# A mixture-of-experts layer in which each expert runs on the 512 rows it takes, not on all 2,048

### What is the reference?

```python
x = x + layernorm(hyena(layernorm(x)))                   # 2048 rows of 128
f = layernorm(x)
f = f + self_attention(layernorm(f) * g1 + be1)          # inside the second block
h = layernorm(f) * g2 + be2
logits = h @ wr                                          # 8 experts
probs = softmax(logits)
top1, top2 = the two largest, m1, m2 = one_hot(top1), one_hot(top2)
loc1 = cumsum(m1, axis=0) - 1
loc2 = cumsum(m2, axis=0) - 1 + m1.sum(0)
m1, m2 = m1 * (loc1 < 512), m2 * (loc2 < 512)            # C = 512 = 2048 / 4
t1, t2 = (probs * m1).sum(-1), (probs * m2).sum(-1)
t1, t2 = t1 / max(t1 + t2, eps), t2 / max(t1 + t2, eps)
buf = zeros(8, 512, 128)
buf[top1, loc1] = h ; buf[top2, loc2] = h                # rows over the limit are dropped
y = (relu(buf @ w1[e] + b1[e]) @ w2[e] + b2[e]) * 0.8    # 128 -> 512 -> 128
out = x + layernorm(f + t1 * y[top1, loc1] + t2 * y[top2, loc2])
```

### Which lines change?

Every expert works on 512 slots only. The normalized rows are stored to HBM. VectorE works out for each choice of a row the slot it has in its expert's list; 32 one-hot matrices of 128 x 128 and a matmul accumulated over them turn this into two lists over the 8 x 512 slots: which row to fetch, and where the result goes. GpSimd issues four indirect transfers of 128 rows for each expert to fetch, and four to scatter its results. TensorE transposes the fetched rows (four transposes for each expert) and the results back (four more); scale and shift of the norm are applied to the turned rows by ScalarE and VectorE. The scattered results of both choices are loaded at the end, multiplied by their gates and added. The area that they are scattered to is filled with zeros during attention, by eight transfers of 256 KB. All eight experts' split weights are held at once: those of six are loaded and split in the stage of attention's output, whose end the experts wait for. The products of an expert with a chunk, in three passes, stay what they were. The diff, its core:

```diff
+    c["c_slots"] = np.concatenate([np.tile(1 + r, (P, 1)), np.tile(1 + P * np.arange(N_SLOT_COL + 1), (P, 1)),
+                                   row.reshape(P, -1), np.tile(CAP * np.arange(NE), (P, 2)),
+                                   1 + 2 * L + r[:, None] + P * np.arange(N_SLOT_COL)], axis=1)
...
+            def clear(m):
+
+                if m == 0:
+                    sp.wait_ge(zero_ready, 1)
+                sp.dma_start(scr["back"][0:2 * L, :].rearrange("(m p r) d -> m p (r d)", m=8, p=P)[m], zero[:, :])\
+                  .then_inc(cleared, 16)
...
+            for e in range(2, NE):
+                ew.load(sp, a, e, raw[e], w_loaded[e])
+            sp.wait_ge(zn_ready, 1)
+            sp.wait_ge(zn_ready_act, 1)
+            sp.dma_start(scr["rows"].rearrange("(i p) d -> p i d", p=P), zn[:, :, :]).then_inc(ro.rows_stored, 16)
...
-            for n in (1, 3):
-                pool.wait_ge(hi_ready, n + 1)
-                pool.tensor_tensor(h_part["lo"][:, bank_cols(n)], h_T[:, bank_cols(n)],
-                                   h_part["hi"][:, bank_cols(n)].bitcast(F32), ALU.subtract)
+            for e in range(2, NE):
+                pool.wait_ge(w_hi_ready, e - 1)
+                ew.pool_lo(pool, e, raw[e])
...
+            def w_hi(e):
+                act.wait_ge(w_loaded[e], 32)
+                ew.scalar_hi(act, e, raw[e]).then_inc(w_hi_ready, 1)
...
+                sp.wait_ge(y_scattered[b], ROW_LOADS * (NE // 2))
+            for half in range(2):
+                t = slice(NT // 2 * half, NT // 2 * (half + 1))
+                for w in range(2):
+                    of = scr["back"][L * w:L * (w + 1), :].rearrange("(i p) d -> p i d", p=P)
+                    sp.dma_start(back[w][:, t, :], of[:, t, :]).then_inc(back_loaded[half], 16)
...
+            def fetch(e):
+
+                if e >= RING:
+                    pool.wait_ge(rows_turned, e - RING + 1)
+                for j in range(CHUNK):
+                    c = CHUNK * e + j
+                    pool.indirect_dma_start(rows[e % RING][:, j, :], None, scr["rows"][:, :],
+                                            bass.IndirectOffsetOnAxis(ap=source[:, c:c + 1], axis=0))\
+                        .then_inc(rows_loaded[e % RING], 16)
+
+            def scatter(e):
+
+                pool.wait_ge(y_rows_ready, e + 1)
+                for j in range(CHUNK):
+                    c = CHUNK * e + j
+                    pool.indirect_dma_start(scr["back"][:, :], bass.IndirectOffsetOnAxis(ap=target[:, c:c + 1], axis=0),
+                                            y_rows[e % 2][:, j, :], None).then_inc(y_scattered[e % 2], 16)
+
+            pool.wait_ge(ro.rows_stored, 16)
+            pool.wait_ge(source_ready, 1)
+            for e in range(RING - 1):
+                fetch(e)
+            pool.wait_ge(target_ready, 1)
+            for e in range(NE):
+                if e + RING - 1 < NE:
+                    fetch(e + RING - 1)
+                scatter(e)
...
+            def upper_rows(e):
+
+                act.wait_ge(rows_turned, e + 1)
+                if e >= 2:
+                    act.wait_ge(hid_mm, (e - 1) * FT)
+                act.activation(h_part[e % 2]["hi"][:, :], ps_t[:, :], ACT.Identity, bias=ro.be2[:, 0:1],
+                               scale=ro.g2[:, 0:1]).then_inc(h_hi_ready, 1)
...
+            def take_y(e):
+
+                act.wait_ge(y_mm, e + 1)
+                if e >= 2:
+                    act.wait_ge(y_turned, e - 1)
+                act.activation(y_T[e % 2][:, :], ps_y[:, e % 2, :], ACT.Identity, bias=ro.b2_T[:, e:e + 1])\
+                   .then_inc(y_T_ready, 1)
+
+            for e in range(NE):
+                upper_rows(e)
+                if e >= 2:
+                    take_y(e - 2)
+                hidden(e)
+            take_y(NE - 2)
+            take_y(NE - 1)
...
+            count = ps_b[:, 0:2 * NT * NE]
+            link(dve.scalar_tensor_tensor(out=flat(kept), in0=count, scalar=float(CAP),
                                           in1=flat(chosen), op0=ALU.is_le, op1=ALU.mult))
+            link(dve.tensor_tensor(place[:, :, :].rearrange("p (i w) e -> p i (w e)", w=2),
+                                   count.rearrange("p (i x) -> p i x", i=NT),
+                                   ro.first.rearrange("p (o x) -> p o x", o=1).to_broadcast([P, NT, 2 * NE]), ALU.add))
+            link(dve.tensor_tensor(place[:, :, :].rearrange("p c e -> p (c e)"),
+                                   place[:, :, :].rearrange("p c e -> p (c e)"), flat(kept), ALU.mult))
+            link(dve.tensor_reduce(slot[:, :], place[:, :, :], AX.X, ALU.add))
+            n = N_SLOT_COL
+            link(dve.tensor_tensor(over[:, :, :],
+                                   slot[:, :].rearrange("p (c o) -> p c o", o=1).to_broadcast([P, 2 * NT, n + 1]),
+                                   ro.bounds.rearrange("p (o j) -> p o j", o=1).to_broadcast([P, 2 * NT, n + 1]),
+                                   ALU.is_ge))
+            dve.tensor_tensor(column[:, :, :], over[:, :, 0:n], over[:, :, 1:n + 1], ALU.subtract)\
+               .then_inc(column_ready, 1)
+            link(dve.tensor_reduce(tens[:, :], over[:, :, 1:n + 1], AX.X, ALU.add))
+            link(dve.scalar_tensor_tensor(out=unit[:, :], in0=tens[:, :], scalar=-float(P), in1=slot[:, :],
+                                          op0=ALU.mult, op1=ALU.add))
+            for c in range(2 * NT):
+                dve.tensor_scalar(back[c % 2][:, c // 2, :], ro.iota, unit[:, c:c + 1], ro.row[:, c:c + 1],
+                                  ALU.is_equal, ALU.mult).then_inc(unit_ready, 1)
+
+            dve.wait_ge(list_mm, 1)
+            link(dve.tensor_copy(found[:, :], ps_t[:, 0:n]))
+            dve.scalar_tensor_tensor(out=empty[:, :], in0=found[:, :], scalar=0.5, in1=ro.spare, op0=ALU.is_lt, op1=ALU.mult)
+            link(dve.tensor_scalar(second_of[:, :], found[:, :], L + 0.5, -float(L), ALU.is_ge, ALU.mult))
+            link(dve.tensor_tensor(second_of[:, :], second_of[:, :], found[:, :], ALU.add))
+            dve.tensor_scalar(source[:, :], second_of[:, :], 1.0, 0.0, ALU.subtract, ALU.max).then_inc(source_ready, 1)
+            dve.scalar_tensor_tensor(out=target[:, :], in0=empty[:, :], scalar=-1.0, in1=found[:, :],
+                                     op0=ALU.add, op1=ALU.add).then_inc(target_ready, 1)
...
+            link(dve.tensor_tensor(gate[:, :, :], share[:, :, :],
+                                   total[:, :].rearrange("p (i o) -> p i o", o=1).to_broadcast([P, NT, 2]), ALU.mult))
+
+            def lower_rows(e):
+
+                dve.wait_ge(h_hi_ready, e + 1)
+                dve.tensor_scalar(full[:, :], ps_t[:, :], ro.g2[:, 0:1], ro.be2[:, 0:1], ALU.mult, ALU.add)\
+                   .then_inc(h_full_ready, 1)
+                dve.wait_ge(h_full_ready, e + 1)
+                dve.tensor_tensor(h_part[e % 2]["lo"][:, :], full[:, :], h_part[e % 2]["hi"][:, :].bitcast(F32),
+                                  ALU.subtract).then_inc(h_lo_ready, 1)
+
+            def lows(e):
+
+                for f in range(FT):
+                    dve.wait_ge(hi_ready, e * FT + f + 1)
+                    dve.tensor_tensor(hid_lo[e % 2][f][:, :], hid[f][:, :], hid_hi[e % 2][f][:, :].bitcast(F32),
+                                      ALU.subtract).then_inc(lo_ready, 1)
+
+            def take_rows(e):
+
+                dve.wait_ge(y_turned, e + 1)
+                if e >= 2:
+                    dve.wait_ge(y_scattered[e % 2], ROW_LOADS * (e // 2))
+                dve.tensor_copy(y_rows[e % 2][:, :, :].rearrange("p j d -> p (j d)"), ps_b[:, :])\
+                   .then_inc(y_rows_ready, 1)
+
+            for e in range(NE):
+                lower_rows(e)
+                if e >= 3:
+                    take_rows(e - 3)
+                lows(e)
+            for e in range(NE - 3, NE):
+                take_rows(e)
...
+            def combine(tiles):
+
+                for w in range(2):
+                    for i in tiles:
+                        ins = dve.scalar_tensor_tensor(out=z[:, i, :], in0=back[w][:, i, :], scalar=gate[:, i, w:w + 1],
+                                                       in1=z[:, i, :], op0=ALU.mult, op1=ALU.add)
+                    link(ins)
...
+            def turn_rows(e):
+
+                pe.wait_ge(rows_loaded[e % RING], ROW_LOADS * (e // RING + 1))
+                if e:
+                    pe.wait_ge(h_full_ready, e)
+                for j in range(CHUNK):
+                    ins = pe.transpose(ps_t[:, P * j:P * j + P], rows[e % RING][:, j, :], ident[:, :])
+                ins.then_inc(rows_turned, 1)
...
+            def turn_y(e):
+
+                pe.wait_ge(y_T_ready, e + 1)
+                if e:
+                    pe.wait_ge(y_rows_ready, e)
+                for j in range(CHUNK):
+                    ins = pe.transpose(ps_b[:, P * j:P * j + P], y_T[e % 2][:, P * j:P * j + P], ident[:, :])
```

(218 more changed lines are left out.)

201 lines of the change are left out of this document (25 added, 176 removed).

### What did one profiled run look like?

One profiled execution on the slowest core, in us unless ns is written; L12 is line 12 of the kernel. 1 busy time (PEld: TensorE's weight loads), 2 busy tenths in 40 slices (PEclk: granted clock), 3 DMA queues, 4 the chain that ended last, 5 costly groups with the idle time before them and its releaser, 6 DMA issues. The chain is left out here.

```text
span 1186.0 us, 18126 instructions
## 1 busy us (share of the span) xinstructions
PE 1058.9 (89%) x6140; PEld 575.9 (49%) x6140; DVE 972.9 (82%) x1348; ACT 849.0 (72%) x1563; POOL 225.4 (19%) x504
## 2 busy tenths in 40 slices
PE   5879994597999999999999999999999669999994
PEld 2679893342333333333333333333333257777773
DVE  5876668586999999999999999999999185877767
ACT  4642521565888888888888888888888646888874
POOL 1300000165531112211211111111111235111200
PEclk9899998698999999999999999999999879999997
DMA  6132020132122112122112212212211111311101
GB/s 148 69 71 81 19 56 10 41 147 72 19 43 50 28 42 48 32 40 48 33 39 43 51 28 40 49 32 41 45 16 15 25 43 50 129 55 53 51 20 36
DMA packets 66012, 58.08 MB, mean 49 GB/s; under 512 B 48951, under 2 KB 59231, under 8 KB 62303
## 3 DMA queue, kind: packets, MB, share of 16 engines
q1 hardware_dynamic: 62668, 55.83, 18.8%
q10 hardware_dynamic: 3228, 1.18, 0.7%
q0 software_dynamic: 32, 0.00, 0.0%
HBM read 37.65 MB, written 5.31 MB: 36 GB/s over the span
## 5 line engine op out<-in xcount | busy, mean ns | idle before, releaser
L1352 DVE TENSOR_REDUCE at_maxes<-ps_m 128x1 f32<-128x1024 f32 x512 | 604.1, 1210 | 45.4 <-PE ps_m L1430 40.7
L1307 ACT ACTIVATE at_prob<-ps_s 128x512 f32<-128x512 f32 x1008 | 520.7, 606 | 111.8 <-PE ps_s L1415 111.7
L1430 PE MATMUL ps_m<-so_k,so_q 64*128 64x512 f32 x1024 | 407.7, 465 | 5.0 <-DVEq L1384 4.2
L1415 PE MATMUL ps_s<-so_q,so_k 64*128 64x512 f32 x1008 | 368.4, 444 | 27.5 <-ACT at_prob L1307 12.1
L1415 PEld LDWEIGHTS ps_s<-so_q,so_k 64*128 64x128 f32 x1008 | 167.0, 184 | 321.6 <-ACT at_prob L1307 296.4
L1446 PE MATMUL ps_o<-at_prob,so_v 128*32 128x512 f32 x2048 | 273.6, 606 | 0.0
L1430 PEld LDWEIGHTS ps_m<-so_k,so_q 64*128 64x128 f32 x1024 | 169.4, 185 | 49.5 <-DVE at_maxes L1352 29.5
L1802 ACT ACTIVATE ex_hid<-ps_h,ex_b_e 128x512 f32<-128x512 f32 x128 | 89.7, 701 | 31.3 <-PE ps_h L1980 28.6
L1232 POOL TENSOR_TENSOR so_neg_parts<-at_neg,at_zeros 128x4 fp32r<-128x4 f32 x64 | 12.9, 202 | 509.8 <-DVE at_neg L1358 509.8
L1803 ACT ACTIVATE ex_hid_hi<-ps_h,ex_b_e 128x512 fp32r<-128x512 f32 x128 | 90.3, 705 | 0.0
L1764 DVE TENSOR_TENSOR ex_hid_lo<-ex_hid,ex_hid_hi 128x512 fp32r<-128x512 f32 x112 | 84.3, 795 | 0.0
(11 more groups left out here) (299 smaller groups left out, 1203.3 us busy)
## 6 DMA issues: line engine op xcount, KB each, us to landing
at_groups<-at_o_out SPq DMA_DIRECT2D x256, 32.0 KB, 2.1
ex_gate_b<-scr_gate SPq DMA_DIRECT2D x8, 1024.0 KB, 4.7
so_k<-scr_k SPq DMA_DIRECT2D x30, 256.0 KB
so_q<-scr_q SPq DMA_DIRECT2D x60, 128.0 KB
ew_w<-in_L_ffn_w_dram SPq DMA_DIRECT2D x16, 256.0 KB, 3.1
so_q<-at_neg_T SPq DMA_DIRECT2D x256, 1.0 KB
hy_m_fwd<-in_c_fwd_dram SPq DMA_DIRECT2D x1, 2112.0 KB, 8.4
hy_m_inv_i<-in_c_inv_dram SPq DMA_DIRECT2D x1, 2112.0 KB, 8.0
```

Of the source, the lines that this page charges most:

```text
L1307: act.activation(prob[n % 3][:, BANK * j:BANK * (j + 1)], score_bank(n * CHUNK + j), ACT.Exp)\
L1352: dve.tensor_reduce(maxes[:, t % NT, half:half + 1], ps_m[:, half, :], AX.X, ALU.max).then_inc(max_done, 1)
L1415: pe.matmul(score_bank(at), k_op[b][0:TILE_ROWS, P * k:P * (k + 1)], q_op[b][0:TILE_ROWS, BANK * c:BANK * (c + 1)], start=True, stop=True)\
L1430: ins = pe.matmul(ps_m[:, c // 2, BANK * (c % 2):BANK * (c % 2 + 1)], q_op[h % G][rows, P * i:P * (i + 1)], k_op[h % G][rows, BANK * c:BAN ...
```

### What were the times without the change?

| | |
|---|---|
| time, median of 3 runs | 1186.09 us (1185.93 to 1186.23) |
| the profiled execution: its time, its span | 1187.84 us, 1186.0 us |
| TensorE, matmuls | 1058.9 us busy, 89% |
| VectorE | 972.9 us, 82% |
| ScalarE | 849.0 us, 72% |
| GpSimd | 225.4 us, 19% |
| attention ends, attention's output begins | about 944.7, 947.2 us |
| expert stage begins | 969.3 us |

### Faster or slower?

New time over old: 0.9959, so close to no change.

The changed kernel takes 1182.5 us (median of 8 runs, 1179.48 to 1186.01) against 1186.86 us before (8 runs, 1185.93 to 1189.91): the ratio is 0.9959, 95% interval 0.9942 to 0.9976. It is faster by 0.4%, where 1136 us was forecast, with a range that ended at 1168.

What follows compares the result with a forecast made beforehand. GpSimd's one queue of 64 indirect transfers was to bound the expert stage: lists near 1023, 83 us of transfers to near 1108, about 6 us for results back, some 22 us to finish: 1136 us, 8 in 10 between 1110 and 1168.

Steps and rivals of the forecast that it cites:

- GpSimd's 83 us of transfers: Expert stage: 64 indirect transfers, eight per expert, go through GpSimd's one queue at an estimated 1.3 us each, 83 us in all.
- TensorE's 56 us of products: Expert stage: TensorE's eight steps with their transposes, about 7 us each, are 56 us and hide behind GpSimd's transfers.
- The size of a transfer: Expert stage: one indirect transfer estimated at 1.3 us, between 0.64 us per plain issue and 2.1 us to a landing.
- The way to a slower kernel that the forecast named: Expert stage: at 2.5 us per indirect transfer, 64 take 160 us and the kernel about 1213 us; chance of slower 0.05.
- Weights: Before the router: GpSimd splits six experts' weights in 18 us from about 965, so the router starts near 983, not 969.3.
- Router and lists: Ahead of the experts: bare router 22.5 us to near 1006, one-hot products 8.6, the rest 8 or 9; lists near 1023.
- The end: After the last scatter: results back in about 6 us, combining, norms and store some 22 us; end near 1136.
- Faster: Whole kernel: the changed kernel would take less time than before, at 1136 us; chance 0.94.

### Why was the prediction wrong?

**The main cause: the fetches and the results took turns.** The change removed 24 of 32 steps of 5.5 us, some 132 us of products, and the time fell by 4 us. What the forecast lacked is a loop between the in-order queues of GpSimd, TensorE and VectorE. GpSimd had the fetch for one expert behind the scatter for another, and the scatter after that needed a result which TensorE and VectorE would only make after turning and splitting the rows of that very fetch. In four turns an expert took 18 to 21 us instead of the 10.2 of its eight indirect transfers. With the fetch moved one place ahead in GpSimd's queue, and nothing else, the kernel took 1143.5 us instead of 1182.5; with all fetches ahead of all scatters 1136.0. With TensorE's and VectorE's orders changed instead it took 1161.3, the loop then going round once for two experts.

The Trainium skill, "Trainium Architecture — The Big Picture", section "Inside one NeuronCore", says that each engine has its own instruction stream and that they meet only through semaphores. The trace agrees: what ends GpSimd's waits ahead of its scatters is a result of VectorE's. It also shows the price of one stream: the fifth expert's fetch, whose list stood ready at 1016.2 and whose buffer was free from 1024.7, started at 1059.78, behind the scatter ahead of it in its queue.

**The step that failed.** The forecast had GpSimd's 83 us of transfers and TensorE's 56 us of products run side by side, so that only the longer counted: it set the last scatter's landing near 1108, and the trace has it at 1155. That sum needs slack between the queues, and the order in the diff left none. GpSimd was idle for 55.9 us ahead of its scatters, waiting for results. Of these, 17.2 lie ahead of the first scatter and 37.8 in the four turns of the loop. The scatters' line on the page of the changed kernel (count, busy us and mean ns, idle before them and what ended most of it):

```profile
L1817 POOL DMA_INDIRECT scr_back<-ex_y_rows,ex_target x32 | 32.9, 1028 | 63.8 <-DVE ex_y_rows L1978 55.9
```

The size of a transfer, 1.27 us against 1.3, came out by luck: it was put between two figures of plain transfers of another queue, 0.64 and 2.1 us, and no row showed an indirect one (their middle is 1.37, with which 64 take 88 us and not 83). TensorE's 56 us were near what it was busy with all fetches ahead of all scatters, 57.2.

**The way to a slower kernel that the forecast named** was an indirect transfer of 2.5 us. That didn't occur; each one costs half. The kernel came near its old time by another way.

**What held.** Weights: the forecast had the router start at 983, it started at 983.2, by two misses that cancel: GpSimd's split began at 968.2 instead of about 965 and took 14.7 us instead of 18. That the split lies on the path is shown: with six experts' weights neither loaded nor split the kernel took 1170.2 us, 12 less than the change. Router and lists: 1023 was forecast and the first fetch started at 1017.1. The two parts of that were each off, in opposite directions: the router, 22.5 us before, took 12.0 to the kept choices (983.2 to 995.2), and the lists took 21.9 us where 17 were added up. The end: 28 us forecast from the last landing, 28.9 measured. Faster was right in direction, but 4 us is not 50.

**What is left without the loop.** The kernel with all fetches ahead of all scatters, at 1136 us, matches the number forecast, but again by misses that cancel: its first fetch started at 1013.1, 10 us ahead of the forecast's lists, and from there to the last landing at 1104.1 it took 91 us where the forecast has 85. The chain through TensorE, ScalarE and VectorE sets 8.04 us an expert there, and GpSimd's pace only the last three experts' scatters; GpSimd waits 7.4 us in all ahead of its scatters. Router, lists and the first fetch, 40.4 us from 983.2 to 1023.7 with TensorE busy on small matmuls only, stay bare, as does the split of the weights.

The start of the stage of attention's output moved by 3.1 us between the two traces. Its third load was issued between 945.6 and 951.2 in the profiled executions of the change and the four kernels made from it, and at 948.1 before, so the 3.1 us lie within the spread of the earlier stages. That filling the scattered area with zeros costs anything isn't shown; no run leaves it out.

### What carries over to other kernels?

When one in-order queue carries both the fetches and the write-backs of a pipeline, write down for each write-back which fetch its consumer chain has passed by then, in the order of every queue it goes through; if that is the fetch just ahead of it, the buffers that are there can't be used. Here one place in the queue was worth 39 us. The sign of it in a profile is a steady stretch in which no engine is busy for half the time and the chain of waits goes round through several of them. A sum of the kind "the longer of the two counts" is only fit for queues in which that slack has been found.

### What did the runs show of the hardware?

An indirect transfer of 128 rows of 512 bytes holds GpSimd for 0.94 to 1.0 us in most cases, 1.1 to 1.5 in some, and the next follows 0.3 us later, for fetches and scatters alike; the last fetch of a turn was on the chain for 2.5 to 4.9 us from its issue to its landing.

Some of VectorE's operations on the router's small tables took a quarter of the time when GpSimd was not at work beside them. In the kernel before, GpSimd subtracted 128 x 512 tiles from 972.40 on; the two products of candidates and ranks (two inputs in SBUF) took 1.27 and 1.32 us. In the changed kernel, with GpSimd idle, each took 0.29. A product with two inputs at 971.54, before GpSimd's subtractions, took 0.29 in the kernel before too. A reduction of one input at 973.87 took 0.29 before as well. Two inputs are not the whole of it: a copy of one input at 980.37 took 1.15 us against 0.17 in the changed kernel, and a sum of two at 981.43 took 0.40 in both. Lines of the kernel before, then one of the changed kernel:

```profile
971.54 0.29 DVE L1849 TENSOR_TENSOR ex_probs<-ex_probs,ex_total 128x128 f32<-128x128 f32 x1
972.40 16.04 POOL L1764 TENSOR_TENSOR ex_hid_lo<-ex_hid,ex_hid_hi 128x512 fp32r<-128x512 f32 x12 [1.65 <-ACT ex_hid_hi L1803]
972.52 1.32 DVE L1840 TENSOR_TENSOR ex_cand<-ex_cand,ex_rank 128x128 f32<-128x128 f32 x1
973.87 0.29 DVE L1841 TENSOR_REDUCE ex_peak<-ex_cand 128x16 f32<-128x128 f32 x1
...
986.41 0.29 DVE L1885 TENSOR_TENSOR ex_cand<-ex_cand,ex_rank 128x128 f32<-128x128 f32 x1
```

The Trainium skill, "SBUF — State Buffer", section "Who interferes with whom", says that a VectorE instruction with two SBUF inputs contends with a GpSimd instruction that reads SBUF, and that a reduction never does. The rows of the products and the reduction agree. It fits that the bare router was shorter than the covered one (12.0 against 22.5 us), but no run takes GpSimd's work alone away.

TensorE's granted clock was 0.50, its level of 1.2 GHz, from 990 to 1020 us of the changed kernel, after 21.9 us without a matmul (969.9 to 991.8). There the one-hot products for the lists took 13.8 us and outlasted VectorE, which had made their matrices in 8.3. VectorE's and TensorE's lines of the timeline of the changed kernel:

```profile
1000.91 8.29 DVE L1933 TENSOR_SCALAR ex_back<-ro_slots,ex_unit 128x128 f32<-128x128 f32 x32
1001.40 13.83 PE L2088 MATMUL ps_t<-ex_column,ex_back 128*128 128x32 f32 x64 [6.27 <-DVE ex_back L1933]
1015.27 0.19 DVE L1937 COPY ex_found<-ps_t 128x32 f32<-128x32 f32 x1 [6.07 <-PE ps_t L2088]
```

The clock moved with the waits: over the expert stage it was 0.72 in the change, 0.82 with the fetch one earlier and 0.88 with all fetches first, with 66.9, 59.6 and 57.2 us of TensorE's time for the same products. So the turns cost some clock as well: the products took 9.7 us longer in all than with all fetches first. On the path, an expert's second product took 4.6 us in one turn of the loop (1085.96 to 1090.55) against 2.8 with the fetch one earlier (1086.76 to 1089.53).
